# State-space scan and experts on one Trainium2 core: a new order of TensorE's and ScalarE's work, 1024-column products, and an expert loop written out

### What does this kernel compute?

```python
# first mixer: 64 heads, 2 sequences of 2048 tokens, state 64 x 8 per head
Bh = _rope(repeat(_rms(Braw)) + B_bias, phi)
Ch = _rope(repeat(_rms(Craw)) + C_bias, phi)
def step(h, inp):
    a_t, u_t, b_t, c_t = inp
    h = a_t[..., None, None] * h + u_t[..., None] * b_t[:, :, None, :]
    y = jnp.einsum('bhpn,bhn->bhp', h, c_t)
    return (h, y)
...
# first feed-forward: 8 experts, 2 for each token, tokens sorted by expert
h = silu(ragged_dot(routed_in, w1, counts)) * ragged_dot(routed_in, w3, counts)
routed_out = ragged_dot(h, w2, counts)
```

### Which lines change?

Four things. On TensorE, the scores of the fourth quarter, and the first exponents of the next step, stand ahead of the first output group and no longer behind it. On ScalarE, the work on turns is cut into its two parts and spread between the exponentials, the fourth quarter of turns is done at the end of the step and no longer in the next one, and the copies of B and C come behind the last two exponentials. On VectorE, the product of scores and D covers both score banks, 1024 columns, in one instruction, with the waits of the second half. In the experts, TensorE's loop is written out for all 72 tiles, and each tile's expert number is loaded once, behind the up matmuls of the tile before, and used for both `up` and `down`.

```diff
--- before.py
+++ after.py
@@ -503,7 +503,8 @@
 
         c_ps, b_ps, y_ps, ns_ps = (ps(n) for n in ("c", "b", "y", "ns"))
         x_ps = [ps(f"x{i}") for i in range(2)]
-        sc_ps = [ps(f"sc{i}") for i in range(2)]
+        both_sc = ctx.enter_context(nc.psum_tensor("p1_ps_sc", [P, 2, 512], F32))
+        sc_ps = [both_sc[:, i, :] for i in range(2)]
         yi_ps, yx_ps = y_ps[:, 0:CT], y_ps[:, CT:2 * CT]
         block = ctx.enter_context(nc.Block())
 
@@ -819,10 +820,10 @@
                     state(t - 2)
                 if t < LAST:
                     turned(t, 0)
-                outputs(t, k, 0, 0)
                 scores(t, p, 3)
                 if more:
                     exponents(t + 1, 1 - p, 0)
+                outputs(t, k, 0, 0)
                 outputs(t, k, 0, 1)
                 if t < LAST:
                     turned(t, 1)
@@ -888,41 +889,48 @@
 
             def step(t, k, c):
                 p = k % 2
-                ahead, soon = t + 3 < T, t + 2 < T
+                ahead = t + 3 < T
                 decays(t, 2)
+                if ahead:
+                    in_turns(t + 3, (k + 3) % NB, 0)
                 decays(t, 3)
-                if soon:
-                    turns(t + 2, (k + 2) % NB, 3)
+                if ahead:
+                    whole_turns(t + 3, (k + 3) % NB, 0)
                 if t and t <= LAST:
                     turned(t - 1, 2)
                     turned(t - 1, 3)
                 if ahead:
-                    turns(t + 3, (k + 3) % NB, 0)
+                    in_turns(t + 3, (k + 3) % NB, 1)
                 decays(t, 4)
                 decays(t, 5)
                 if ahead:
-                    turns(t + 3, (k + 3) % NB, 1)
+                    whole_turns(t + 3, (k + 3) % NB, 1)
+                if t + 2 < T:
+                    magnitude(t + 2, p, 0)
+                decays(t, 6)
+                if ahead:
+                    in_turns(t + 3, (k + 3) % NB, 2)
+                decays(t, 7)
                 if k == NB - 1 and t + 1 < T:
                     held_bc(c + 1)
-                if soon:
-                    magnitude(t + 2, p, 0)
-                decays(t, 6)
-                decays(t, 7)
+                if ahead:
+                    whole_turns(t + 3, (k + 3) % NB, 2)
                 if 2 <= t < LAST + 2:
                     state(t - 2)
                 if t < LAST:
                     turned(t, 0)
-                if ahead:
-                    turns(t + 3, (k + 3) % NB, 2)
-                if soon:
+                if t + 2 < T:
                     magnitude(t + 2, p, 1)
                 if t + 1 < T:
                     decays(t + 1, 0)
                     decays(t + 1, 1)
-                if soon:
+                if t + 2 < T:
                     sines(t + 2, p)
                 if t < LAST:
                     turned(t, 1)
+                if ahead:
+                    in_turns(t + 3, (k + 3) % NB, 3)
+                    whole_turns(t + 3, (k + 3) % NB, 3)
 
             def state(t):
 
@@ -936,13 +944,12 @@
                     e.activation(own(ST[r, t % NB, 0, 0, h * HD:h * HD + HD]), own(x_ps[i % 2][r, h * HD:h * HD + HD]), ACT.Copy
                                  ).then_inc(S["x_ok" if h else "kept"], 1)
 
-            def turns(s, k, u):
-                in_turns(s, k, u)
-                whole_turns(s, k, u)
-
+            def all_turns(s):
+                for u in range(NQ):
+                    in_turns(s, s, u)
+                    whole_turns(s, s, u)
             for s in range(2):
-                for u in range(NQ):
-                    turns(s, s, u)
+                all_turns(s)
                 if s == 0:
                     held_bc(0)
                 for v in range(2):
@@ -950,8 +957,7 @@
                 sines(s, s)
             for n in range(2):
                 decays(0, n)
-            for u in range(NQ - 1):
-                turns(2, 2, u)
+            all_turns(2)
             for k in range(NB):
                 step(k, k, 0)
             for c in range(1, NC - 1):
@@ -993,10 +999,11 @@
                                            in1=tr[:, p, g % 2, g // 2, :], op0=ALU.add, op1=ALU.mult).then_inc(S["prodB"], 1)
 
             def decayed(t, p, n):
-                at_least(e, S["sc_mm"], t, U, n + 1)
-                at_least(e, S["x_ok"], place["D", t, n], 1, 1)
+                at_least(e, S["sc_mm"], t, U, n + 2)
+                at_least(e, S["x_ok"], place["D", t, n + 1], 1, 1)
                 at_least(e, S["yi_mm"], t, U, 4 - 2 * U if n < 4 else 0)
-                e.tensor_tensor(M[:, m_slot(p, n), :], sc_ps[n % 2][:, :], D[:, n, :], ALU.mult).then_inc(S["m_ok"], 1)
+                m = m_slot(p, n)
+                e.tensor_tensor(M[:, m:m + 2, :], both_sc[:, :, :], D[:, n:n + 2, :], ALU.mult).then_inc(S["m_ok"], 2)
 
             def new_state(t, p, k):
 
@@ -1027,10 +1034,8 @@
                     products(t, k, c, 2 * q + 1)
                     if q:
                         decayed(t, p, 2 * q - 2)
-                        decayed(t, p, 2 * q - 1)
                     elif later:
                         decayed(t - 1, 1 - p, U - 2)
-                        decayed(t - 1, 1 - p, U - 1)
                         if 2 <= t < LAST + 2:
                             new_state(t - 2, p, (k + 2) % NB)
                     if q == 2 and later:
@@ -1043,7 +1048,6 @@
             for k in range(NB):
                 step(T - NB + k, k, NC - 1)
             decayed(T - 1, 1, U - 2)
-            decayed(T - 1, 1, U - 1)
             outputs(T - 1, 1)
 
 
@@ -1832,7 +1836,7 @@
             e.wait_ge(W["k6_in"], 16 * 13)
 
             def expert(j):
-                return e.value_load(tab[0:1, bass.ds(j + NTILE, 1)], min_val=0, max_val=NE)
+                return e.value_load(tab[0:1, NTILE + j:NTILE + j + 1], min_val=0, max_val=NE)
 
             def turn_x(j, i):
                 p = i % 2
@@ -1842,8 +1846,7 @@
                     m = e.transpose(xt_ps[p][:, k * P:(k + 1) * P], x[:, i, k * P:(k + 1) * P], ident[:, :])
                 m.then_inc(S["xt_mm"], 1)
 
-            def up(j, p):
-                x = expert(j)
+            def up(j, p, x):
                 at_least(e, S["xt_ok"], j, 1, 1)
                 at_least(e, S["h_ok"], j, 1, -1)
                 for k in range(KT):
@@ -1858,8 +1861,7 @@
                     m = e.transpose(ht_ps[p][0:HH, i * P:(i + 1) * P], h[:, p, i * HH:(i + 1) * HH], ident[:, :])
                 m.then_inc(S["ht_mm"], 1)
 
-            def down(j, p):
-                x = expert(j)
+            def down(j, p, x):
                 at_least(e, S["ht_ok"], j, 1, 1)
                 at_least(e, S["o_ok"], j, 1, -1)
                 for i in range(2):
@@ -1867,25 +1869,21 @@
                                  start=(i == 0), stop=(i == 1))
                 m.then_inc(S["o_mm"], 1)
 
-            def step(j, i, last=False):
-                p = i % 2
-                if not (isinstance(j, int) and j == 0):
+            turn_x(0, 0)
+            before, now = None, expert(0)
+            for j in range(NTILE):
+                p = j % 2
+                if j:
                     turn_h(j - 1, 1 - p)
-                up(j, p)
-                if not last:
-                    turn_x(j + 1, (i + 1) % NX)
-                if not (isinstance(j, int) and j == 0):
-                    down(j - 1, 1 - p)
-            turn_x(0, 0)
-            for i in range(NX):
-                step(i, i)
-            with e.Fori(1, NTILE // NX - 1) as j:
-                for i in range(NX):
-                    step(j * NX + i, i)
-            for i in range(NX):
-                step(NTILE - NX + i, i, i == NX - 1)
+                up(j, p, now)
+                if j < NTILE - 1:
+                    after = expert(j + 1)
+                    turn_x(j + 1, (j + 1) % NX)
+                if j:
+                    down(j - 1, 1 - p, before)
+                before, now = now, after
             turn_h(NTILE - 1, 1)
-            down(NTILE - 1, 1)
+            down(NTILE - 1, 1, before)
 
         @block.scalar
         def _(e):
```

### What does the profiler show before the change?

The page is one execution under the profiler, slowest core; times in us unless marked ns, Lnnn a source line. Parts: engine busy times, 40 slices in busy tenths (PEclk is TensorE's granted clock), DMA queues, the critical chain, the costliest instruction groups (busy, mean ns, idle before and its releaser), DMA issues. The chain is left out here.

```text
span 2704.9 us, 61578 instructions
## 1 busy us (share of the span) xinstructions
PE 2159.2 (80%) x19761; PEld 1584.5 (59%) x19762; DVE 1936.6 (72%) x5279; ACT 1540.5 (57%) x3098; POOL 1486.3 (55%) x2287
## 2 busy tenths in 40 slices
PE   8947888888888878888887799784888847758887
PEld 5625555555565555565555688563444435548887
DVE  4539999999999999999999344465222257747776
ACT  5658888998999888888895122453111112212222
POOL 2437777887788777777787133342111144415444
PEclk9977888898888898888897899787999978879999
DMA  5766666665666666656664476343122233321110
GB/s 173 239 200 167 164 167 164 167 186 156 175 172 167 167 167 165 175 158 159 167 179 120 130 234 202 127 136 108 66 70 68 63 92 116 115 79 44 47 43 31
DMA packets 295365, 373.44 MB, mean 138 GB/s; under 512 B 44852, under 2 KB 234870, under 8 KB 295126
## 3 DMA queue, kind: packets, MB, share of 16 engines
q1 hardware_dynamic: 285254, 343.10, 45.5%
q0 software_dynamic: 9872, 27.28, 3.0%
HBM read 151.03 MB, written 85.00 MB: 87 GB/s over the span
## 5 line engine op out<-in xcount | busy, mean ns | idle before, releaser
L667 POOL TENSOR_TENSOR p_CR<-p_pc 128x256 f32<-128x256 f32 x512 | 373.4, 729 | 218.2 <-DVE p_pc L986 195.9
L671 POOL TENSOR_TENSOR p_BR<-p_pb 128x256 f32<-128x256 f32 x512 | 373.3, 729 | 26.0
L999 DVE TENSOR_TENSOR p_M<-p_ps_sc,p_D 128x512 f32<-128x512 f32 x512 | 327.3, 680 | 71.6 <-PE p_ps_sc L748 71.6
L748 PE MATMUL p_ps_sc<-p_CR,p_BR 64*128 64x128 f32 x4096 | 321.7, 300 | 69.0 <-DVE p_M L999 47.7
L748 PEld LDWEIGHTS p_ps_sc<-p_CR,p_BR 64*128 64x128 f32 x4096 | 272.5, 201 | 129.4 <-issue 101.1
L881 ACT ACTIVATE p_D<-p_ps_x 128x512 f32<-128x512 f32 x512 | 275.4, 589 | 80.5 <-PE p_ps_x L714 78.9
L763 PE MATMUL p_ps_y<-p_M,p_uexp 128*32 128x128 f32 x4096 | 290.8, 295 | 3.3 <-issue 2.3
L986 DVE SCALAR_TENSOR_TENSOR p_pc<-p_ps_c,p_beta,p_cs 128x256 f32<-128x256 f32 x512 | 243.1, 475 | 31.2 <-DMA p_sn<-p_tr_s 28.4
L763 PEld LDWEIGHTS p_ps_y<-p_M,p_uexp 128*32 128x32 f32 x4096 | 228.0, 118 | 46.0 <-issue 31.8
L986 DVE SCALAR_TENSOR_TENSOR p_pc<-p_ps_c,p_beta,p_sn 128x256 f32<-128x256 f32 x512 | 242.7, 474 | 0.0
L992 DVE SCALAR_TENSOR_TENSOR p_pb<-p_ps_b,p_beta,p_cs 128x256 f32<-128x256 f32 x512 | 242.6, 474 | 0.0
(11 more groups left out here) (278 smaller groups left out, 5417.1 us busy)
## 6 DMA issues: line engine op xcount, KB each, us to landing
p_cs<-p_tr_c SPq DMA_DIRECT2D x256, 256.0 KB, 4.0
p_sn<-p_tr_s SPq DMA_DIRECT2D x256, 256.0 KB, 4.5
p_phib<-scratch_phi SPq DMA_DIRECT2D x256, 128.0 KB, 3.1
p_x<-scratch_rt SPq DMA_DIRECT2D x72, 128.0 KB, 2.0
scratch_ro<-p_o POOLq DMA_DIRECT2D x72, 128.0 KB, 2.0
p_xT<-in_xT SPq DMA_DIRECT2D x64, 128.0 KB, 4.4
scratch_u<-p_u SPq DMA_DIRECT2D x16, 512.0 KB, 3.6
scratch_wu<-p_wu SPq DMA_DIRECT2D x16, 512.0 KB, 4.3
```

The lines of the kernel that those rows point to most:

```text
L667: e.tensor_tensor(CR[:, p, g, :], pc[:, g % 2, 0, :], pc[:, g % 2, 1, :], ALU.add).then_inc(S["rotC"], 1)
L671: e.tensor_tensor(BR[:, p, g, :], pb[:, g % 2, 0, :], pb[:, g % 2, 1, :], ALU.add).then_inc(S["rotB"], 1)
L748: m = e.matmul(sc_ps[half][:, (g * 2 + b) * L:(g * 2 + b + 1) * L], BR[half * 64:half * 64 + 64, p, 2 * q + g, b * L:(b + 1) * L], CR[half ...
L999: e.tensor_tensor(M[:, m_slot(p, n), :], sc_ps[n % 2][:, :], D[:, n, :], ALU.mult).then_inc(S["m_ok"], 1)
```

### What were the times without the change?

| what | value |
|---|---|
| time, median of 3 runs | 2707.72 us (2707.1 to 2717.12) |
| the profiled execution | 2706.93 us, its span 2704.9 us |
| busy over the span | PE 2159.2, PE weight loads 1584.5, DVE 1936.6, ACT 1540.5, POOL 1486.3 us |
| decayed product of VectorE (L999), 512 columns | 512 of them, 327.3 us, 680 ns each; idle before them 71.6 us |
| the same from 1000 to 1183 us | 71 of them, eight to a step of the scan |
| up matmuls of the experts (L1850) | 288 of them, 128.7 us; idle before them 44.3 us, 43.7 us of it issue |

### What was predicted before the run?

The prediction took the scan's cycle through ScalarE's exponentials and TensorE's outputs and scores, not VectorE, and the experts' tile ring as bounds; 2707.7 - 51 (scan) - 36 (experts) = about 2620 us, range 2575 to 2665.

### What happened to the run time?

Run time went down by 2.5%.

| kernel | median (runs) | ratio to the kernel before, 95% interval |
|---|---|---|
| before | 2707.41 us (2702.88 to 2717.12, 4) | 1 |
| changed | 2642.4 us (2633.55 to 2648.06, 4) | 0.9752 [0.9714, 0.9791] |

The change makes the kernel 65 us faster. The profiled execution of the changed kernel took 2633.55 us, its span 2631.8 us, beside 2706.93 and 2704.9 us before. From the first decayed product to the end of the last, the scan took 1282.0 us before and takes 1252.6 us after. From the first to the last tile, the up matmuls of the experts took 271.3 us (1890.2 to 2161.5) and take 225.5 us (1861.1 to 2086.6). The two shares, 29.4 and 45.8 us, are together the 73 us between the two spans, within the few microseconds by which the rest moves.

A forecast was written before the change was run, and what follows sets the result against it.

The forecast's parts named there:

- 36 us in the experts: Experts on TensorE: hiding the expert number's load behind the previous tile's up matmuls saves 0.5 us for 72 tiles.
- 51 us in the scan: Scan: the changed orders and the 1024-column product together save 0.8 us a step over 64 steps.
- 1.85 of outputs: Scan, TensorE: outputs run ahead of the fourth-quarter scores; the new order takes their 1.85 us out of the cycle.
- 0.7 for a slow start: Scan, TensorE: 0.7 us given back, since the scores then start after a slow stretch of TensorE.
- what closes the cycle: Scan: VectorE, nearly full, was said not to close it; ScalarE's exponentials through TensorE's outputs and scores did.
- the nine steps that I read: Scan: nine steps in which VectorE waited 16.0 us for fourth-quarter scores, 1.8 us a step.
- a scaling between two exponentials: Scan, ScalarE: a scaling of turns placed between two exponentials costs about 0.4 us.
- 0.3 us of new waits: Scan: 0.3 us a step taken off the gain for new waits.
- Every fourth step: Scan, ScalarE: copies of B and C leave the place before the last exponentials; some 1.5 us gained in such steps.
- a quarter of 0.3 us a step: Scan, VectorE: the 1024-column product saves 0.3 us a step, a quarter counted, as VectorE is not the closing engine.
- the sum of 0.8 us: Scan, per step: about 0.75 plus 0.35 us less 0.3 us for new waits, 51 us in 64 steps.
- The way to be slower: Scan: exponentials up to 2 us later, the 1024-column product waits, 0.8 us a step, 2723 us; slower had chance 0.03.

The follow-up runs named there:

- the fastest kernel: The changed kernel with only the first half of ScalarE's step put back to the order of before: 2593.77 us, scan 1212.3 us.

### Why was the prediction right in its direction and where its sum was off?

The forecast was 2620 us, from 36 us in the experts and 51 us in the scan. Measured were 2642.4 us, 65 us less than before. The range held because the experts gave 9 to 13 us more than forecast while the scan gave less than two thirds of its 51 us: 29 us by the two traces, 20 us by the sum of its parts. By single parts, in the order in which they were added: the experts' part 45 us (tile distance) to 49 us (medians), TensorE's order 43 us, the wide product about 7 us, the second half of ScalarE's new order 19 us, and its first half minus 49 us. The main cause of the gain is therefore two parts of like size, the expert's number loaded behind the up matmuls and TensorE's scores ahead of its outputs. The main reason why it is not larger is ScalarE's new order in the first half of a step: the changed kernel with that half alone as before took 2593.8 us.

**Experts, forecast 36 us: right in mechanism, too small.** The prediction said that a tile is a ring (up matmuls, silu, product, transposes of h, up again) and that the 0.61 us in front of the up matmuls are the load of the expert's number and the loop's register work. With the experts' part alone the kernel took 2662.7 us beside 2711.5 us, and the tile distance fell from 3.82 to 3.19 us. With the loop only written out, and the load left where it was, it took 2700.7 us, with 3.62 us a tile. So the loads were 0.43 us and the rest of the loop 0.20 us a tile. I had counted 0.5 us; the whole gap went.

**TensorE's order, forecast 1.15 us a step (1.85 of outputs less 0.7 for a slow start): right in mechanism, too large.** It measured 43 us, 0.67 us a step. This is the term that made the sum too high, by some 31 us. Three readings were at fault. The first is the 1.85 us. The step that I read had its output group at the lower level of TensorE's clock (granted clock 0.50). Counted along TensorE's timeline of the kernel before, from the group's first matmul to the first of the fourth-quarter scores, the group took over 1.5 us in 35 of the 64 steps and 1.0 us in the other 29, 1.45 us in the mean. With 1.45 in place of 1.85 the term is 0.75 us a step, 48 us, beside the 43 us measured; the 0.7 us for a slow start came from no row, and no run shows it apart. The second: the step said that VectorE is not what closes the cycle. That held in 38 of 64 steps, in which the fourth-quarter product waited 70.6 us in all. In the other 26 VectorE did not wait there, and a step without a wait takes 18.89 us on VectorE alone. The two go together: the output group was slow in 33 of the 38 steps with the wait and in 2 of the 26 without. What an order of TensorE can give ends where VectorE never waits: 20.03 less 18.89 us, 1.1 us a step, if every wait were to go. With the new order and the experts' part alone 27.5 us of waits for scores were left. The third was the stretch: the nine steps that I read waited 1.8 us each and took 20.6 us, the 64 steps 1.1 us each and 20.03 us.

**ScalarE's order, forecast 0.4 us a step for a scaling between two exponentials and 0.3 us of new waits: right in size by luck, wrong in place.** Its first half cost 49 us, 0.76 us a step, against 0.7 us, but the 0.3 us had no row behind it, and most of the cost came from elsewhere. In the step compared, the scaling between the exponentials is the smaller part, 0.4 us: what stands ahead of the first of them, the fourth quarter of turns with about 1.2 us, was only named among the ways to be slower. The wait it brings showed as told there, VectorE 19.4 us for the second exponential, but the larger one is TensorE's, 73.6 us in its transposes of B, which share their two banks with the exponents and must wait until ScalarE has read them. With the first half as before these are 0 and 11.1 us, and VectorE's whole idle time in the scan falls from 63.0 to 27.6 us. TensorE's granted clock over the scan rose in the same run, from 0.88 to 0.94; how much of the 49 us is the clock's was not measured apart.

**Every fourth step, in which ScalarE copies B and C, forecast 1.5 us: right in mechanism, somewhat smaller.** With ScalarE's first half as before, the second half of the new order, in which those copies stand behind the last exponentials, took the mean of those steps from 19.93 to 18.81 us, 1.1 us, and the kernel from 2613.0 to 2593.8 us. What was not foreseen is that VectorE's next rotation then waits for the late copies: 12.6 us in the changed kernel, none before, and 1.5 us once the first half is back.

**The wide product, forecast a quarter of 0.3 us a step, 5 us, which the sum of 0.8 us then leaves out: the size is about right.** It measured 6.9 us, with intervals that overlap. One product of 1024 columns takes 1.215 us against 1.27 us for a pair, and the step without a wait fell by 0.26 us, or 17 us in 64 steps, most of which does not show in the time; VectorE's waits for the sines rose by 10 us beside it.

**The way to be slower, forecast as 0.8 us a step of waiting for late exponentials, 51 us, with a time of 2723 us: the cost came, the time did not.** The first half of ScalarE's order cost 49 us. But TensorE's order, the wide product and the second half gained 69 us in the same steps. With TensorE's order of before, the changed kernel took 2676.6 us, 14 us more than the kernel with the experts' part alone.

On ScalarE's two table loads a step, the profile has 1.28 us for each. The Trainium skill, "ScalarE: Activation LUTs", section "What ACT_TABLE_LOAD costs", gives about 1283 ns and a drain of about 1380 ns on top. The trace agrees with the first and shows no second: the load starts at 788.31, as the rounding before it ends at 788.29, and the exponential starts at 789.60, when the load is over.

### What carries over to other kernels?

When several engines pass work round in a ring, find a step in the timeline in which the busiest engine never waits: it bounds what a new order of the others can give, and the mean of all steps, not of a chosen stretch, tells the distance to it. Price a piece of work from many steps too: the output group that took 1.85 us in the step that was read took 1.0 us in nearly half of them. Work moved into idle time of an engine is not free ahead of what others wait for: 1.65 us of side work cost 0.76 us a step here, although the engine's busy time hardly changed. And a change with several parts should be run in parts even when it is faster: here one half of one part took back 49 of 117 us. In this loop of short tiles the register load stood behind transposes that wait for data and just ahead of the matmuls that need it, and 0.42 us of it was exposed; behind the matmuls of the tile before, no gap of it was left.

### What did the runs show that I had not expected?

TensorE's granted clock over the scan differs between kernels with the same matmuls: 0.85 with TensorE's old order inside the change (1298.7 us), 0.87 in the kernel before (1282.0 us), 0.88 in the change (1252.6 us), 0.91 with TensorE's new order and the experts' part (1243.5 us), 0.94 with ScalarE's whole order of before inside the change (1233.0 us) and 0.94 in the fastest kernel (1212.3 us). It does not follow TensorE's idle time over the scan, which is 219 us in the kernel before, 200 us in the changed one and 228 us in the fastest. In the kernel before, an output group ran for 1.85 us (1007.95 to 1009.80) at a granted clock of 0.50, soon after TensorE had waited 3.07 us for an exponential; the next one, of the same matmuls, ran for 1.0 us from 1011.48 at 1.00. (Columns: stretch, its us, busy us of PE, weight loads, DVE, ACT, POOL, granted clock, DMA share, GB/s; the kernel before.)

```profile
1007.90:1009.80 1.90, 1.90 (x25) 1.34 (x24) 0.72 (x2) 1.71 (x4) 1.83 (x3) 0.50 0.16 29
1011.40:1013.00 1.60, 1.60 (x32) 1.23 (x28) 1.60 (x4) 1.39 (x3) 0.00 (x0) 1.00 0.00 0
1028.50:1030.40 1.90, 1.90 (x25) 1.33 (x24) 1.53 (x4) 1.70 (x4) 1.75 (x3) 0.50 0.71 228
```

How much of the difference between the kernels is the clock and how much the waits was not measured apart.

A load of a register from a table in TensorE's queue took 0.30 us, and 0.47 us with the register work that follows it.
